# Inverse block scales in PSUM and shared banks for two kinds of transposes, in the feed-forward part of an adaLN transformer block

## The edit

The inverse block scales move from SBUF (a half of `hid_scale`) to a PSUM bank of their own (`norm_ps`), double buffered by 128 columns. To make that bank free, the transposed normalised tiles lose theirs (`hq_ps`) and go into columns 384 to 511 of the two banks of `hid_ps`, beside the transposed hidden tiles. For that, TensorE waits for the copy of the previous normalised pair before it transposes hidden tiles, and ScalarE waits for both kinds of transposes before it copies either.

```diff
-        hid_scale = sbuf("hid_scale", [P, RING, 2, PAIR * HB])
+        hid_scale = sbuf("hid_scale", [P, RING, PAIR * HB])
...
-        hq_ps, gate_ps, up_ps, hid_ps, down_ps = (psum(n, b) for n, b in (
-            ("hq_ps", 1), ("gate_ps", PAIR), ("up_ps", PAIR), ("hid_ps", PAIR), ("down_ps", 1)))
+        gate_ps, up_ps, hid_ps, down_ps, norm_ps = (psum(n, b) for n, b in (
+            ("gate_ps", PAIR), ("up_ps", PAIR), ("hid_ps", PAIR), ("down_ps", 1), ("norm_ps", 1)))
+        turned_tile = slice(IC * P, IC * P + D)
...
             @block.scalar
                 def slot(j, t):
                     n = j - H_LAG
+                    if exists(j):
+                        act.wait_ge(hq_turned, j + 1)
                     if exists(n):
                         act.wait_ge(hid_turned, n + 1)
...
                     if exists(j):
-                        act.wait_ge(hq_turned, j + 1)
                         if after(j, 2):
                             act.wait_ge(up_done, j - 1)
-                        nc.scalar.activation(hq_t[:, t, :], hq_ps[:, 0, 0:PAIR * P], ACT.Copy).then_inc(hq_t_done, 1)
+                        nc.scalar.activation(hq_t[:, t, :].rearrange("p (a k) -> p a k", a=PAIR),
+                                             hid_ps[:, :, turned_tile], ACT.Copy).then_inc(hq_t_done, 1)
...
             @block.vector
                     if exists(n):
-                        inverse, scale = at(hid_scale, n)[:, 0, :], at(hid_scale, n)[:, 1, :]
+                        first = (t + 1) % 2 * P
+                        inverse, scale = norm_ps[:, 0, first:first + PAIR * HB], at(hid_scale, n)
...
                         dve.wait_ge(hid_done, n + 1)
+                        dve.sem_inc(dve_passed, 1)
                         nc.vector.tensor_reduce(inverse, values, axis=AX.X, op=ALU.max,
                                                 apply_absolute_value=True).then_inc(tile_order, 1)
...
             @block.tensor
                 def slot(j, t):
                     n = j - H_LAG
+                    if exists(j) and after(j, 1):
+                        pe.wait_ge(hq_t_done, j)
                     if exists(n):
+                        if isinstance(j, int) and j == N_PAIRS:
+                            pe.wait_ge(hq_t_done, N_PAIRS)
                         pe.wait_ge(hid_q_done, n + 1)
...
                         pe.wait_ge(hq_copied, j + 1)
-                        if after(j, 1):
-                            pe.wait_ge(hq_t_done, j)
                         for a in range(PAIR):
-                            last = nc.tensor.transpose(hq_ps[:, 0, a * P:(a + 1) * P],
+                            last = nc.tensor.transpose(hid_ps[:, a, turned_tile],
                                                        hq[:, t, a * D:(a + 1) * D], ident[:, :])
```

More of the change, by code:

```diff
@@ L1212, in slot @@
                         nc.gpsimd.tensor_tensor(blocks(hid_q[:, t, SCALED:]), blocks(at(hid, n)[:, SCALED:]),
-                                                wide(at(hid_scale, n)[:, 1, SCALED // BLOCK:],
+                                                wide(at(hid_scale, n)[:, SCALED // BLOCK:],
                                                      (PAIR * I - SCALED) // BLOCK),
@@ L1302, in slot @@
                         nc.vector.tensor_tensor(blocks(hid_q[:, (t + 1) % 2, 0:SCALED]), blocks(at(hid, n)[:, 0:SCALED]),
-                                                wide(at(hid_scale, n)[:, 1, 0:SCALED // BLOCK], SCALED // BLOCK),
+                                                wide(at(hid_scale, n)[:, 0:SCALED // BLOCK], SCALED // BLOCK),
                                                 ALU.mult).then_inc(hid_part_scaled, 1)
```

## The program it belongs to

```python
h = _layernorm(x) * (1 + ca) + sa
x = x + ga * attention(h, w_qkv, w_out, rel_bias)
h = _layernorm(x) * (1 + cb) + sb
x = x + gb * ffn(h, w_gate, w_up, w_down)

def fp4_quant_dequant(x):               # blocks of 16 along the last axis
    scale = jnp.max(jnp.abs(xb), axis=-1, keepdims=True) / 6.0
    scale = jnp.maximum(scale, 1e-12)
    xn = xb / scale
    idx = jnp.searchsorted(_MID, jnp.abs(xn))
    return (_GRID[idx] * jnp.sign(xn) * scale).reshape(shape)

def fp4_linear(x, w):
    return jnp.einsum('bsk,nk->bsn', fp4_quant_dequant(x), fp4_quant_dequant(w))

def ffn(x, w_gate, w_up, w_down):
    return fp4_linear(jax.nn.silu(fp4_linear(x, w_gate)) * fp4_linear(x, w_up), w_down)
```

## Baseline

| what | value |
|---|---|
| median time | 1520.42 us |
| the profiled execution: time, span | 1519.38 us, 1517.6 us |
| mean granted TensorE clock, whole span | 0.969 of full speed |
| 1401 to 1428.5 us (first slots, with rest of the norm): busy VectorE, GpSimd | 26.12, 23.23 of 27.5 us |
| 1456 to 1470 us (steady loop): busy TensorE, VectorE, ScalarE, GpSimd | 9.56, 13.39, 5.83, 9.19 of 14 us |
| granted clock 1428.5 to 1498 us; 1498 to 1517 us | 1.00; 0.50 |
| steady loop, start of line 1302 (VectorE rescale) in two slots | 1457.28, 1464.03 us, 0.41 us each |
| steady loop, TensorE from its first transpose to the end of the up product | 1464.68 to 1468.14 us |
| steady loop, TensorE down product | 1467.98 us, 1.50 us |
| steady loop, line 1292 (silu times up), line 1264 (ScalarE constants) | 0.87 us, 0.79 us |
| line 1325 x16: shortest, median, longest | 0.893, 1.944, 1.962 us |
| line 1319 x16: shortest, median, longest | 0.170, 0.805, 1.550 us |

### Profiler output for the unedited kernel

One profiled execution on the slowest core, in us unless ns is written; L12 is line 12 of the kernel. 1 busy time (PEld: TensorE's weight loads), 2 busy tenths in 40 slices (PEclk: granted clock), 3 DMA queues, 4 the chain that ended last, 5 costly groups with the idle time before them and its releaser, 6 DMA issues. The chain is left out here.

```text
span 1517.6 us, 64442 instructions
## 1 busy us (share of the span) xinstructions
PE 1386.5 (91%) x26885; PEld 921.5 (61%) x26885; DVE 1360.3 (90%) x1587; ACT 1029.6 (68%) x1683; POOL 517.3 (34%) x490
## 2 busy tenths in 40 slices
PE   6599999999999999999999999999999998874666
PEld 2255666666666666666666666666666665552555
DVE  7488999999999999999999999999999999987996
ACT  4467777777777777777777777777777777642342
POOL 4311232223322222233222322232223223566865
PEclk9899999999999999999999999999999999987897
DMA  6525554445444444444445555555455444300000
GB/s 196 150 58 126 130 128 123 119 123 128 124 119 121 128 123 121 110 120 118 115 109 125 131 128 124 130 131 126 119 123 127 123 119 116 79 23 0 15 14 28
DMA packets 138884, 165.84 MB, mean 109 GB/s; under 512 B 21696, under 2 KB 100736, under 8 KB 138832
## 3 DMA queue, kind: packets, MB, share of 16 engines
q1 hardware_dynamic: 136848, 160.21, 42.5%
q0 software_dynamic: 1840, 4.52, 1.2%
q10 hardware_dynamic: 144, 0.39, 0.1%
HBM read 9.85 MB, written 4.19 MB: 9 GB/s over the span
## 5 line engine op out<-in xcount | busy, mean ns | idle before, releaser
L715 ACT ACTIVATE scores<-scores,low 128x1024 f32<-128x1024 f32 x512 | 587.3, 1148 | 343.0 <-DVE low L774 336.6
L787 DVE STREAM_TRANSPOSE p_turned<-scores 128x2048 f32<-128x2048 f32 x256 | 589.8, 2304 | 0.0
L774 DVE CUSTOM_DVE_ANT_0 scores<-s_ps,strip 128x1024 f32<-128x1024 f32 x384 | 460.0, 1223 | 116.8 <-PE s_ps L895 67.0
L895 PE MATMUL s_ps<-k_set,q_set 32*64 32x512 f32 x8192 | 537.8, 602 | 27.2 <-DMA k_set<-stage 15.2
L914 PE MATMUL o_ps<-p_turned,v 32*64 32x256 f32 x16384 | 477.0, 376 | 6.3 <-ACT y_out L702 6.3
L914 PEld LDWEIGHTS o_ps<-p_turned,v 32*64 32x64 f32 x16384 | 419.7, 132 | 96.1 <-issue 52.9
L626 POOL TENSOR_TENSOR y_out<-y_out,row_inv 128x512 f32<-128x512 f32 x128 | 133.1, 1040 | 733.5 <-ACT y_out L702 733.5
L895 PEld LDWEIGHTS s_ps<-k_set,q_set 32*64 32x64 f32 x8192 | 192.7, 132 | 214.0 <-issue 137.6
L629 POOL TENSOR_TENSOR x_sb<-x_sb,y_out 128x512 f32<-128x512 f32 x128 | 165.0, 1289 | 10.2
L762 DVE TENSOR_REDUCE low<-scores 128x1 f32<-128x1024 f32 x128 | 155.8, 1217 | 1.5 <-ACT scores L743 1.4
L854 PEld LDWEIGHTS o_ps<-wout_gated,o_t 128*128 128x128 f32 x1024 | 123.2, 194 | 47.2 <-issue 40.3
(11 more groups left out here) (117 smaller groups left out, 767.4 us busy)
## 6 DMA issues: line engine op xcount, KB each, us to landing
q_set<-stage SPq DMA_DIRECT2D x512, 64.0 KB, 2.1
k_set<-stage SPq DMA_DIRECT2D x512, 64.0 KB, 2.0
v<-v_stage SPq DMA_DIRECT2D x64, 384.0 KB, 4.8
h_unit<-hT SPq DMA_DIRECT2D x32, 512.0 KB, 5.1
v<-v_stage SPq DMA_DIRECT2D x32, 512.0 KB, 3.4
v<-v_stage SPq DMA_DIRECT2D x64, 256.0 KB, 4.7
v<-v_stage SPq DMA_DIRECT2D x64, 128.0 KB, 4.5
x_sb<-x_in SPq DMA_DIRECT2D x4, 512.0 KB, 6.6
```

Of the source, the lines that this page charges most:

```text
L715: nc.scalar.activation(scores[:, r, :], scores[:, r, :], ACT.Exp, scale=scale, bias=low[:, r:r + 1], accum_out=row_sum[:, s:s + 1]).then_i ...
L774: nc.vector.tensor_tensor_reduce(out=scores[:, r, :], in0=s_ps[:, s % SLOTS, :], in1=strip[a][:, first:first + T], scale=-1.0, scalar=BIG, ...
L787: nc.vector.transpose(p_turned[:, run, i % QT:i % QT + 2, :].rearrange("p s k -> p (s k)"), scores[:, i % SCORE_RING:i % SCORE_RING + 2, : ...
L895: last = nc.tensor.matmul(s_ps[DH * side:DH * side + DH, t % SLOTS, half * HALF:(half + 1) * HALF], q_set[a][rows, dims, at:at + DH], k_se ...
```

## Measured

Faster: a run takes 1.3% less time than it did.

The kernel after the change took 1499.72 us (median of 4 runs, 1499.58 to 1502.01), the kernel before 1521.15 us beside it: ratio 0.9865, 95% interval 0.9848 to 0.9882. That is 21 us less, and outside the predicted range of 1501 to 1516. The span of the profiled execution fell from 1517.6 to 1497.8 us, by 19.8; the profiled execution before was one of the quicker ones (1519.38 us). In the code after, the multiply of silu and up is line 1298, the rescale 1308, the block maxima 1315, the scale 1325, the reciprocal 1329, the divide 1331, the exponent mask 1334; GpSimd has lines 1205, 1208 and 1214.

A forecast was written before the change was run, and what follows sets the result against it. It took GpSimd's three instructions plus the rescale and mask that exclude them as the bound, 5.5 us per slot: 1.25 us less over 10.3 slots, 13 us, plus perhaps 1 in the first slots, giving 1507 us, range 1501 to 1516.

The forecast's parts named there:

- The cause: Steady loop: VectorE sets the pace, partly waiting for GpSimd; the inverse in PSUM spares 1.7 us of VectorE work per slot.
- An instruction whose operands all lie in SBUF waits for GpSimd: Rule for VectorE in the steady loop: all operands in SBUF means waiting for GpSimd; reading PSUM means no wait.
- 1.06 us from the divide and 0.6 us from the scale instruction: VectorE, each slot: the divide falls from 1.95 to about 0.89 us, the scale from 0.82 to about 0.2.
- The transposes in shared banks cost nothing: Added waits of TensorE and ScalarE for the shared PSUM banks stand behind copies that end early, and cost nothing.
- Slots of 5.5 us: Steady loop: GpSimd's three instructions plus rescale and mask, which exclude them, give slots of 5.5 us, 1.25 less.
- some 5.1 us: TensorE's 3.5 us from first transpose to end of up product, then VectorE's multiply and rescale: some 5.1 us per slot.
- 10.3 slots of gain, and a tail without any: About 10.3 slots between 1428.5 and 1498 us save 13 us, the first slots perhaps 1; no gain counted behind them.
- The less lucky order, slots of 6.4 us: GpSimd's first instruction starts just before the rescale, which waits for all of it: slots about 6.4 us, gain 4 to 5.

## Looking back

### Why the prediction was right in kind and too small in size

**The cause: right.** The divide by the inverse scale (line 1325 before) had both tensor inputs in SBUF and waited in the steady loop each time for the GpSimd instruction that was running. It took 1.95 us of a slot of 6.75; its own time is 0.89. With the inverse scale in PSUM it takes 0.89 us whatever GpSimd does, and the slot is 5.29 us; that is the main cause of the 21 us. With that operand alone in PSUM, and the block maxima still in SBUF, the kernel took 1499.27 us, 0.9874 of the kernel before, where the full change (1499.72 us) took 0.9865. With all operands in SBUF but GpSimd's rounding instructions cut to 64 of 704 columns, the divide took 0.89 to 0.95 us in the loop, slots were 5.29 us and the kernel took 1495.05 us. That shows the wait, not the place of the operand as such, to be what was paid for.

**"An instruction whose operands all lie in SBUF waits for GpSimd": too broad.** Before the change the block maxima (0.87 us) and the reciprocal (0.43 us) had all operands in SBUF and never waited, in any of their 16 instances. What waited were the instructions with two tensor inputs in SBUF and those of the type TENSOR_SCALAR. The forecast took no harm from it, since it used the rule for the divide, the scale, the rescale and the mask alone.

**1.06 us from the divide and 0.6 us from the scale instruction: sizes right, but they don't weigh the same.** Both durations came out as forecast, at 0.89 and 0.19 us after the change. With the scale instruction alone freed, the kernel took 1515.44 us: the divide behind it met GpSimd a little earlier and waited for it (2.22 us in one slot), or slipped in ahead (0.89 us), and the exponent mask waited instead. With the divide alone freed, the scale instruction still took 0.54 us (0.19 of them its own), and that cost 0.4 us of the whole feed-forward stretch (108.67 against 108.31 us, one trace each): the mask behind it ended 0.39 us behind GpSimd's second instruction with or without it.

**The transposes in shared banks cost nothing: right as far as shown.** With them alone the feed-forward stretch took 128.77 us against 128.68, slots of 6.75 us both times. They make room: the PSUM tensors of this part take eight banks before and after, and the inverse scales now have one of them. The Trainium skill, page "PSUM — Partial Sum Buffer", section "PSUM bank collisions raise a hardware error", says that two engines must not be in one bank and the same group of 32 partitions at once, whatever columns they use; by it the inverse scales need a bank that no other engine is in at the same time. No run here shows it, and the inverse in PSUM without the shared transposes wasn't tried.

**Slots of 5.5 us: the step that failed.** The prediction added GpSimd's three instructions and the two vector instructions that exclude them (1.68 + 1.68 + 1.13 + 0.4 + 0.4 us and gaps), took that as the bound, and so forecast 1.25 us less per slot. The slot fell to 5.29 us, by 1.46. GpSimd's round in the trace after is 5.21 and 5.37 us in two neighbouring slots (starts of its first instruction at 1443.18, 1448.39 and 1453.76). The terms that were too large are the third instruction, 0.95 us for 1.13 once the divide no longer holds it up, and the vector rescale, which starts ahead of GpSimd's first instruction, adds nothing in one slot and 0.18 us in the next, and not 0.4. The gaps were too small: 0.5 us, where the sum leaves 0.2. Nor is this round what holds the slot alone. With GpSimd's busy time down from 26.41 to 9.76 us in six slots of the changed kernel, the slot stayed at 5.32 us.

The other sum of the prediction, "some 5.1 us", names the loop that is left: TensorE's transposes, gate and up products, then the multiply and rescale on VectorE. The parts that it gives, 3.5 + 0.87 + 0.41 us, make 4.8 us and leave 0.3 for all hand-offs. Measured were 3.4 us on TensorE, 1.2 on VectorE, 0.43 to 0.46 from the up product to the multiply and 0.10 to 0.24 from the rescale to the transposes, in all 5.22 and 5.36 us in turn, 5.29 in the mean. With a third of the down product left out, which is not in this loop, slots stayed at 5.31 us, though TensorE lost 3 us of busy time in six slots; so TensorE's 90% is not the bound either. Two rounds of nearly the same length thus run side by side. By these figures a shorter loop through TensorE would bring about 0.1 us per slot before GpSimd's round of 5.21 us binds, an estimate that no run tests.

**10.3 slots of gain, and a tail without any: too few, and the larger part of the error.** The forecast was 13 us in 10.3 slots, 1 us in the first slots and nothing behind the last. In the feed-forward stretch 20.4 us were saved: 16.04 in the ten distances from the multiply of pair 5 to that of pair 15, 2.75 before them and 1.58 behind. The slot that was forecast 0.21 us too long explains some 2 us of the 6.4 that were missing. The rest is gain that was not counted: the distances into the loop had been longer than the steady ones before (7.25 and 7.75 us, after it 6.10 and 5.22), the first slots, mixed with the norm, gave more than the 1 us, and the tail, which I took as fixed, gave 1.58. In the tail the mask of the last pair ended 6.55 us behind the last multiply before and 5.01 after, because before it waited for GpSimd's third instruction, which had itself waited for the divide, and after only for the second; from that multiply to GpSimd's next addition went 7.55 us before and 6.01 after, and from there to the end 13.63 and 13.59 us. TensorE's mean granted clock in the tail was 0.54 before and 0.70 after, but the path to that addition does not run over TensorE.

**The less lucky order, slots of 6.4 us: did not come.** In the trace after, GpSimd's first instruction never got ahead of the rescale in the steady loop. In two neighbouring slots the rescale starts first (1442.90 against 1443.18 us, and 1448.29 against 1448.39), and GpSimd's instruction is the one that stretches, to 1.86 us in the second. The margin there is 0.10 us, and no run shows what keeps the order.

### What to carry to other kernels

An elementwise instruction whose duration in the profile is well above that of another of the same shape, and which ends a constant time behind a GpSimd instruction (here 0.74 to 0.75 us for 704 columns), is waiting for it, though the profile counts it as busy. Moving one small operand to PSUM frees it; here 44 columns per partition were enough, and it was the wide instruction's second operand that mattered, not the small instruction before it. To forecast the gain, look for the loops between engines that bind next and count their hand-offs, then apply the gain to every slot that holds the instruction, the first and last ones too. In this kernel GpSimd still costs some 11 us at the two ends: with its rounding work cut to 64 of 704 columns the changed kernel took 97.3 us for the feed-forward stretch in place of 108.31, and none of that came from the steady loop.

### What the runs showed of the hardware

- Whichever of the divide (both inputs in SBUF) and GpSimd's instruction starts first holds the other off: the divide 0.06 us ahead of GpSimd ran in 0.89 us and stretched GpSimd's instruction from 1.68 to 2.36 us; 0.21 us behind, it took 2.22 us itself.
- The waiting instruction gets in between two GpSimd instructions that are 0.18 us apart, and the wait moves on rather than going away: in one of the first slots before the change the divide ended 0.75 us behind GpSimd's first instruction (1405.89 against 1405.14), GpSimd's second, which had started at 1405.32, took 2.10 us for its 1.68, and the mask 1.88.
- A slot with VectorE busy 28.22, TensorE 28.68 and GpSimd 26.41 of 31.74 us didn't get shorter with less work: GpSimd (and with it VectorE, to 26.03) and then TensorE were lightened, each in a run of its own, and the slot stayed within 0.03 us of 5.29.
